# Edge features as a fourth quarter of the gathered rows, and edge loads in 125 partitions

## The edit

The edge arrays are loaded in 125 partitions of 200 edges, in one transfer each; the memsets of the tails on VectorE go, and a memset of `nat_dst` on GpSimd comes in their place. The DRAM rows become 4 parts of 32 floats (512 B) instead of 3 (384 B). The fourth part, the edge features, is written when `attN`'s rows have been gathered; `to4` copies x[src] alone; the sum and the relu come after the gather in order of dst. The second gather buffer moves into `work`, whose front the step `final(0)` uses as well.

```diff
-ER = 196
-EL = EDGES - (P - 1) * ER
-EG = 7
+EP, ER = 125, 200
+EG = 8
...
-        g4_buf = [T2[:, i * N5:(i + 1) * N5] for i in range(2)]
+        g4_buf = [T2[:, 0:N8], work[:, 0:N8]]
...
-            sp.wait_ge(tails_set, 1)
-            natural(nat_dst, dst, ids_in)
             sp.wait_ge(keys_set, 1)
+            sp.dma_start(nat_dst[0:EP, :], dst.rearrange("(p r) -> p r", r=ER)).then_inc(ids_in, 16)
+            sp.wait_ge(keys_set, 2)
             flat_keys(flat_src, src, src_in)
             flat_keys(flat_dst, dst, dst_in)
-            sp.wait_ge(tails_set, 2)
-            natural(nat_w, ew, nat_in)
-            natural(nat16, ea16, nat_in)
-            natural(nat32, ea32, nat_in)
+            sp.dma_start(nat_w, ew.rearrange("(p r) -> p r", r=ER)).then_inc(nat_in, 16)
+            sp.dma_start(nat16, ea16.rearrange("(p r) w -> p (r w)", r=ER)).then_inc(nat_in, 16)
+            sp.dma_start(nat32, ea32.rearrange("(p r) w -> p (r w)", r=ER)).then_inc(nat_in, 16)
...
-                    sp.wait_ge(act_n[(NB - 1) % 2], before["msg", 2, NB - 1].act + 1)
                     for b in range(NB):
-                        if b:
-                            sp.wait_ge(dve_n[(b - 1) % 2], before["to4", b - 1].dve + 1)
-                        edge_rows(b)
-                        sp.wait_ge(act_n[b % 2], before["to4", b].act + 2)
-                        sp.dma_start(row5.rearrange("(p m) w -> p m w", p=P)[:, b * KB * C:(b + 1) * KB * C, 0:ROW4],
+                        sp.wait_ge(act_n[b % 2], before["to4", b].act + 1)
+                        sp.wait_ge(dve_n[b % 2], before["to4", b].dve + 1)
+                        sp.dma_start(row8_block[b][:, :, 0:ROW4],
...
+            nc.gpsimd.memset(nat_dst, 0).then_inc(keys_set, 1)
...
                 if b >= 2:
-                    pool.wait_ge(act_n[1], before["from4", b - 2].act + 1)
-                    pool.wait_ge(dve_n[1], before["from4", b - 2].dve + 1)
+                    pool.wait_ge(dve_n[1], before["from4", b - 2].dve + 2)
+                elif b == 1:
+                    for l in range(2):
+                        pool.wait_ge(dve_n[l], before["final", 0, NB - 2 + (l + NB) % 2].dve + 2)
                 for i, m in tiles(b):
-                    gather(g4_buf[b % 2][:, i * ROW5:(i + 1) * ROW5], row5, jI, m, g4[b % 2])
+                    gather(g4_buf[b % 2][:, i * ROW8:(i + 1) * ROW8], row8, jI, m, g4[b % 2])
...
                 act.dma_start(rows128(attS, b), att_buf[b % 2]).then_inc(atts_out[b % 2], 16)
+                act.dma_start(row8_block[b][:, :, 3 * F:4 * F],
+                              att_buf[b % 2].rearrange("p (m w) -> p m w", w=ATT)[:, :, A32:A32 + F]).then_inc(atts_out[b % 2], 16)
...
-                act.wait_ge(dve_n[l], n.dve + 1)
-                one(nc.scalar.activation(o[:, :, 0:F], o[:, :, 0:F], ACT.Relu), l)
...
-                copy(1, HB[1].rearrange("p (m f) -> p m f", f=F), g4_buf[b % 2].rearrange("p (m w) -> p m w", w=ROW5)[:, :, 0:F])
-                for v, o in enumerate((T1, D)):
+                for v, (o, f) in enumerate(((T1, ACT.Relu), (D, ACT.Copy))):
                     wait_pe(1, n.pe + v + 1)
-                    copy(1, blk(o, b), ps[1][v][:, 0:W])
+                    one(nc.scalar.activation(blk(o, b), ps[1][v][:, 0:W], f), 1)
...
-                dve.wait_ge(ra_in, 16 * (2 * NB + b + 1))
-                one(v.tensor_tensor(r4_buf[l].rearrange("p (m w) -> p m w", w=ROW4)[:, :, 0:F],
-                                    ps[l][0][:, 0:W].rearrange("p (m f) -> p m f", f=F),
-                                    RA[:, :].rearrange("p (m w) -> p m w", w=ATT)[:, :, A32:A32 + F], ALU.add), l)
+                one(v.tensor_copy(r4_buf[l].rearrange("p (m w) -> p m w", w=ROW4)[:, :, 0:F],
+                                  ps[l][0][:, 0:W].rearrange("p (m f) -> p m f", f=F)), l)
...
-                        rows = g4_buf[b % 2].rearrange("p (m w) -> p m w", w=ROW5)
-                        v.tensor_tensor(X3[1].rearrange("p (m f) -> p m f", f=F), rows[:, :, F:2 * F], rows[:, :, 2 * F:3 * F],
-                                        ALU.add).then_inc(dve_n[1], 1)
-                        dve.wait_ge(act_n[1], n.act + 2)
+                        rows = g4_buf[b % 2].rearrange("p (m w) -> p m w", w=ROW8)
+                        for q, o in enumerate((HB[1], X3[1])):
+                            one(v.tensor_tensor(o.rearrange("p (m f) -> p m f", f=F), rows[:, :, q * F:(q + 1) * F],
+                                                rows[:, :, (3 - q) * F:(4 - q) * F], ALU.add), 1)
+                        dve.wait_ge(act_n[1], n.act + 1)
```

More of the change, by code:

```diff
@@ L50 @@
 ROW4 = 2 * F
-ROW5 = 3 * F
+ROW8 = 4 * F
 FULL = EDGES // 256
@@ L75 @@
     "mlp": (2, 1, 1, 0, 0), "edge": (5, 5, 1, 0, 0), "score": (1, 1, 0, 0, 0), "attend": (8, 0, 5, 0, 0),
-    "scale": (1, 1, 1, 0, 0), "to_row4": (2, 2, 1, 0, 0), "from_row4": (2, 3, 1, 0, 0), "final": (1, 3, 2, 0, 0),
+    "scale": (1, 1, 1, 0, 0), "to_row4": (2, 1, 1, 0, 0), "from_row4": (2, 2, 2, 0, 0), "final": (1, 3, 2, 0, 0),
 }
@@ L162, in dram @@
             return nc.dram_tensor(name, shape, dt, kind="Internal").ap()
-        attN = dram("attN", (P * ER, ATT))
+        attN = dram("attN", (EDGES, ATT))
         attS = dram("attS", (ROWS, ATT))
-        row5 = dram("row5", (ROWS, ROW5))
-        thirds = row5.rearrange("n (t f) -> (n t) f", f=F)
+        row8 = dram("row8", (ROWS, ROW8))
+        quarters = row8.rearrange("n (t f) -> (n t) f", f=F)
         table = dram("table", (ROWS, F))
@@ L194, in build @@
         work = sb("work", [P, 8 * W])
-        nat32, nat_w, nat_dst = big[:, 0:ER * F], big[:, J:J + ER], big[:, J + 256:J + 256 + ER].bitcast(I32)
+        nat32, nat_w, nat_dst = big[0:EP, 0:6400], big[0:EP, 6400:6600], big[:, 6600:6800].bitcast(I32)
         flat_src, flat_dst = (work[:, a:a + SC].bitcast(I32) for a in (3200, 3456))
@@ L198, in build @@
         nat_att = big[:, 4 * J - ER * ATT:4 * J]
-        nat16 = work[:, 0:ER * 16]
-        assert 4 * J - ER * ATT >= J + 512 and ER * 16 <= 3200 and 4224 + 2 * SC <= 7 * W
+        nat16 = work[0:EP, 0:3200]
+        assert 4 * J - ER * ATT >= 6800 and 4224 + 2 * SC <= 7 * W
         NS, NE, PF, QB = (sb(n, [P, J], U8) for n in ("not_start", "not_end", "first_seg", "last_seg"))
@@ L247, in build @@
         rowb = X3[0][0:1, 0:2 * P + 1]
-        sG, jI, home3 = (sb(n, [P, C * NT], I32) for n in ("src_id", "src_row", "home_third"))
+        sG, jI, home4 = (sb(n, [P, C * NT], I32) for n in ("src_id", "src_row", "home_quarter"))
         sU = sb("src_end", [P, C * NT], I32)
@@ L267, in build @@
         keys_set = sem("keys_set")
-        tails_set = sem("natural_tails_set")
         src_in, dst_in, ids_in = sem("src_in"), sem("dst_in"), sem("dst_ids_in")
@@ L326, in build @@
         ra_rows = RA[:, :].rearrange("p (m w) -> p m w", w=ATT)
-        N4, N5 = KB * C * ROW4, KB * C * ROW5
+        N4, N8 = KB * C * ROW4, KB * C * ROW8
         r4_buf = [T1[:, i * N4:(i + 1) * N4] for i in range(2)]
-        g4_buf = [T2[:, i * N5:(i + 1) * N5] for i in range(2)]
+        g4_buf = [T2[:, 0:N8], work[:, 0:N8]]
+        row8_block = [row8.rearrange("(p m) w -> p m w", p=P)[:, b * KB * C:(b + 1) * KB * C, :] for b in range(NB)]
         before, _ = count_steps()
@@ L407, in _ @@
                 sp.dma_start(upd.rearrange("(b p r) w -> b p (r w)", b=NB, p=P)[b], zeros).then_inc(zeroed, 16)
-                sp.dma_start(row5.rearrange("(b p r) w -> b p (r w)", b=NB, p=P)[b].rearrange("p (t q) -> p t q", t=3),
-                             zeros.rearrange("p (t q) -> p t q", t=1).to_broadcast([P, 3, W])).then_inc(zeroed, 16)
+                sp.dma_start(row8.rearrange("(b p r) w -> b p (r w)", b=NB, p=P)[b].rearrange("p (t q) -> p t q", t=4),
+                             zeros.rearrange("p (t q) -> p t q", t=1).to_broadcast([P, 4, W])).then_inc(zeroed, 16)
             with nc.allow_non_contiguous_dma(reason="end marks"):
@@ L453, in _ @@
                 sp.dma_start(attN.rearrange("(p r) w -> p (r w)", r=ER)[:, i * ER8 * ATT:(i + 1) * ER8 * ATT],
-                             nat_att[:, i * ER8 * ATT:(i + 1) * ER8 * ATT]).then_inc(attn_out, 16)
+                             nat_att[0:EP, i * ER8 * ATT:(i + 1) * ER8 * ATT]).then_inc(attn_out, 16)
             after_sort(1, 2)
@@ L458, in _ @@
             for i in range(2):
-                sp.wait_ge(atts_out[i], 16 * uses(NB + 1 - i))
+                sp.wait_ge(atts_out[i], 32 * uses(NB + 1 - i))
             def lane_done(l, n):
@@ L549, in _ @@
             assert done[0] == N_CONST
-            limit = {n: pool.to_reg(n - 1) for n in (NODES, ROWS, 3 * ROWS)}
+            limit = {n: pool.to_reg(n - 1) for n in (NODES, ROWS, 4 * ROWS)}
             def gather(o, t, index, m, signal):
@@ L571, in tiles @@
                 return [(k * C + c, c * NT + b * KB + k) for k in range(KB) for c in range(C)]
-            pool.wait_ge(ids_in, 32)
+            pool.wait_ge(ids_in, 16)
```

(20 more changed lines are left out.)

## The computation

```python
x = _layernorm(x + _L0_gnn_ref(x, edge_index, edge_attr_16, ...))   # MLP of x[dst] and edge_attr_16, summed by src
x = _layernorm(x + _L1_gnn_ref(x, edge_index, ...))                 # attention by src, 4 heads
x = _layernorm(x + _L2_gnn_ref(x, src, dst, edge_weight, ...))      # weighted x[dst], summed by src
x = _layernorm(x + _L3_gnn_ref(x, edge_attr_32, ..., edge_index))   # below
# L3: out = x, then for l in range(5): out = relu(_gine_layer(x, ...)), where
#   msg = relu(x[src] + edge_attr_32); agg = segment_sum(msg, dst)
#   h = relu(((1 + eps_l) * x + agg) @ W1_l.T + b1_l); return h @ W2_l.T + b2_l
```

## The kernel as it stood

| what | value |
| --- | --- |
| time, median of 3 (lowest to highest) | 2660.54 us (2659.81 to 2661.94) |
| the profiled execution | 2652.32 us, span 2650.5 us |
| granted TensorE clock, mean | 0.824 |
| busy: PE, DVE, ACT, POOL | 36%, 47%, 19%, 56% |
| chain that ended last | DVE 23%, PE 22%, POOL 21%, issue 11%, SP's queue 9%, ACT 7%, DMA 6% |
| gathers of `x[dst]`, first and last start | 28.0 and 273.0 us |
| gathers of `attN`, first and last start | 314.4 and 568.4 us |
| third pass of the edge rows, on the chain: first and last load start | 1599.61 and 1660.67 us |
| last scatter of layer 2's updates starts | 1652.2 us |
| gathers of the rows in order of dst, first and last start | 1677.9 and 2055.7 us |

### Profiler output for the unedited kernel

One profiled execution on the slowest core, in us unless ns is written; L12 is line 12 of the kernel. 1 busy time (PEld: TensorE's weight loads), 2 busy tenths in 40 slices (PEclk: granted clock), 3 DMA queues, 4 the chain that ended last, 5 costly groups with the idle time before them and its releaser, 6 DMA issues.

```text
span 2650.5 us, 13528 instructions
## 1 busy us (share of the span) xinstructions
PE 960.4 (36%) x3694; PEld 562.5 (21%) x3694; DVE 1243.2 (47%) x2401; ACT 514.0 (19%) x888; POOL 1473.3 (56%) x1457
## 2 busy tenths in 40 slices
PE   0100010110138666547556453526666636500000
PEld 0000000000024434312334332314444413300000
DVE  7700679778862633344642550267777662200000
ACT  0001000000013344100243231116656512200000
POOL 4777277777774472000472067520777077777777
PEclk9999999999999879767788686869888868855555
DMA  0115522220022112000112316312333100000000
GB/s 24 39 40 200 187 69 52 70 64 13 12 69 77 57 41 66 7 19 0 55 45 76 133 58 169 97 36 68 88 87 95 40 12 12 11 11 11 11 11 11
DMA packets 107127, 148.47 MB, mean 56 GB/s; under 512 B 54747, under 2 KB 74787, under 8 KB 102308
## 3 DMA queue, kind: packets, MB, share of 16 engines
q1 hardware_dynamic: 45842, 79.50, 8.8%
q0 software_dynamic: 46080, 34.22, 6.9%
q10 hardware_dynamic: 15120, 33.83, 3.6%
HBM read 80.55 MB, written 67.68 MB: 56 GB/s over the span
## 4 chain that ended last, share of the span: by engine, by line
DVE 23%; PE 22%; POOL 21%; issue 11%; SPq 9%; ACT 7%; DMA 6%; POOLq 0%; DVEq 0%; ACTq 0%
POOL out L565 15%; PE ps L865 10%; DVE rest L1303 5%; SPq L362 4%; DVE rest L1304 4%; POOL work L560 3%; DMA edge_rows<-attS 3%; SPq L380 3%; ACT big L703 3%; POOL upd L565 3%; DVE big L1599 2%; PE ps L931 2%; PE ps L928 2%; PE ps L936 2%; PE ps L977 2%
## 5 line engine op out<-in xcount | busy, mean ns | idle before, releaser
L560 POOL DMA_INDIRECT work<-table,from x132 | 147.5, 1118 | 493.9 <-SPq L501 454.5
L555 POOL DMA_INDIRECT big<-row,src_row x196 | 206.8, 1055 | 196.6 <-ACT work L653 113.0
L565 POOL DMA_INDIRECT out<-rest,src_end x196 | 203.1, 1036 | 127.0 <-DMA out<-big 64.9
L555 POOL DMA_INDIRECT big<-attN,edge_id x196 | 193.9, 989 | 101.8 <-issue 61.3
L555 POOL DMA_INDIRECT big<-in_x,src_id x196 | 200.1, 1021 | 62.6 <-issue 62.6
L555 POOL DMA_INDIRECT big<-in_x,big x196 | 186.5, 952 | 82.8 <-issue 59.5
L565 POOL DMA_INDIRECT out<-big,dst_end x196 | 193.0, 985 | 66.2 <-issue 64.7
L977 PE MATMUL ps<-ident,rest 128*128 128x128 f32 x160 | 50.3, 441 | 470.5 <-DVEq L1296 470.5
L1303 DVE TENSOR_TENSOR rest<-rest 128x128 f32<-128x128 f32 (+1 forms) x510 | 171.3, 336 | 17.6
L1304 DVE TENSOR_TENSOR rest<-rest 128x128 f32<-128x128 f32 (+1 forms) x510 | 166.1, 326 | 0.0
L1568 DVE SCALAR_TENSOR_TENSOR big<-ps,cols,work 128x896 f32<-128x896 f32 x42 | 48.3, 1151 | 216.4 <-ACT work L672 216.4
(11 more groups left out here) (315 smaller groups left out, 2510.4 us busy)
## 6 DMA issues: line engine op xcount, KB each, us to landing
edge_rows<-attS SPq DMA_DIRECT2D x21, 1134.0 KB
big<-in_x ACTq DMA_DIRECT2D x49, 256.0 KB, 3.0
out<-big ACTq DMA_DIRECT2D x49, 256.0 KB, 2.1
row<-work SPq DMA_DIRECT2D x7, 1344.0 KB
table<-work SPq DMA_DIRECT2D x21, 448.0 KB, 2.4
attN<-big SPq DMA_DIRECT2D x7, 1134.0 KB, 14.9
attS<-big ACTq DMA_DIRECT2D x7, 1134.0 KB, 4.3
work<-upd SPq DMA_DIRECT2D x14, 448.0 KB, 3.3
```

The costliest lines, as they stand in the source:

```text
L555: nc.gpsimd.indirect_dma_start(out=o, out_offset=None, in_=t, in_offset=bass.IndirectOffsetOnAxis(ap=index[:, m:m + 1], axis=0)).then_inc( ...
L560: nc.gpsimd.indirect_dma_start(out=o, out_offset=None, in_=t, in_offset=bass.IndirectOffsetOnAxis(ap=index[:, m:m + 1], axis=0), bounds_ch ...
L565: nc.gpsimd.indirect_dma_start(out=t, out_offset=bass.IndirectOffsetOnAxis(ap=index[:, m:m + 1], axis=0), in_=i, in_offset=None, bounds_ch ...
```

## A guess before measuring

SyncE's queue was taken to hold up the start, with GpSimd setting the pace once it is freed. The sum was 2660.5 - 103 - 40 + 3, about 2521 us, range 2495 to 2552 us.

## Timing with the edit

The edit saved 6.0% of the run time.

The kernel takes 2501.31 us (median of 4, 2498.65 to 2503.6) against 2660.32 us beside it (median of 4): a ratio of 0.9401, interval 0.9385 to 0.9417, or 159.0 us less.

The account below looks back on a forecast made before the run.

Parts of the forecast that it names:

- the queue at the start: Start, SyncE: two one-partition transfers take 30.11 and 86.52 us; whole rectangles remove these 117 us, VectorE's chain about 130 us sooner.
- GpSimd as the next limit: First stage: GpSimd's gathers then set the pace, through at about 790 us, so first updates start some 103 us sooner.
- the rows before layer 3: Before layer 3: without reload and relu, steps of about 12 us fall to a store of 5 to 6: 40 us gone.
- the second add on VectorE: Dense stretch behind the final step: one more add on VectorE costs some 3 us.
- the short pieces: Storing 3,584 pieces of 128 B at 70 us a block could delay attN gathers, near 2750 us; chance of slower 0.03.
- the late buffer: Second block's gather must wait for the final step, but its consumer lies behind 100 dense steps: hidden, no cost.

## Looking back

### Why the time came out so

**The main cause.** The kernel became 159 us faster mostly because two loads of edge features, of 127 partitions each, no longer run on about one DMA engine out of 16. At 27 GB/s they filled SyncE's queue until some 220 us; the weights, the zeros and the return trip of the sort stood behind them. With these two loads cut into 112 and 15 partitions and nothing else changed, the kernel took 2560.37 us instead of 2658.68, 98 us of the gain. The whole of the new loading, in 125 partitions, took 2550.89 us by itself, 107.8 us of the gain. The rest is the edge features as a fourth part of the rows, which gained 43.7 us alone.

**Right in its place, wrong in its cause: the queue at the start.** The prediction said that the two transfers into the single last partition take 30.11 and 86.52 us of SyncE's queue by themselves and that loads in whole rectangles remove them. The rows name these two transfers, but they only waited. With them left out and the 127 partitions kept, the kernel took 2662.19 us, no gain, and the waits of 30.12 and 90.02 us moved to the next two entries of the queue. With the large loads on all DMA engines the same two transfers were issued in 0.25 us each. The 125 partitions removed the last-partition transfers and the slow loads in one step, so that the forecast held in this part by luck. The figure of some 130 us by which VectorE's chain, the sort and the table behind it, should come sooner was too small for the same reason: the weights had waited as well, so that the zeros begin 168 us sooner, the sort's wait for its return trip shrank by 147 us (162.2 to 14.8), and layer 0's table stores start 148 us sooner (880.9 to 732.9).

The number of DMA engines is told by the Trainium skill, page "DMA: Bandwidth & Descriptors", section "Why a DMA increments its semaphore by 16 and not by 1": a transfer runs on the largest number up to 16 that divides the outermost dimension, other than 1, of both its sides, with 127 partitions as its example for one; by that rule 125 partitions get five. The trace agrees: the loads' share of the 16 engines, without the gathers, was 0.08 with 127 partitions and 0.32 with 125.

**Right: GpSimd as the next limit.** The prediction let VectorE's chain come 130 us sooner but the first updates only 103, since GpSimd would not be through with its gathers before about 790 us. Its last gather of x[src] started at 793.5 us, TensorE waited 55 us for it, the first updates started 99.8 us sooner (894.6 to 794.8), and they were in use 104.7 us sooner. That is also why the wrong cause did no harm to the sum: whatever the queue gave beyond that went into a wait. Two runs confirm the limit: with the loads in 125 partitions GpSimd's gathers began at 5.9 us and the kernel took 2550.89 us; with the loads cut into 112 and 15 they began at 27.4 us and it took 2560.37. The 9.5 us are about as much as the end of the gathers moved (10.6 us). The forecast did not see that the 125 partitions would also slow the last store of `attN`, on GpSimd's chain, to 9.32 us, against 4.08 us from 128 partitions in the run with 112 and 15.

**Right, a little too small: the rows before layer 3.** The seven reloads of edge rows and the relu behind them went, and 46.2 us with them, where 40 were forecast. A step was estimated at 5 to 6 us; the stretch of seven took 30.2 us, 4.3 each, as two buffers overlap their stores. With the fourth part of the rows alone the kernel took 2615.02 us, 43.7 us less, although the sort there waited 7.8 us longer for the wider table to be zeroed (170.0 instead of 162.2 us), a cost that the full change hides behind GpSimd's gathers.

**Wrong in sign, small: the second add on VectorE.** It was put down as a cost of 3 us in the dense stretch. That stretch became 8.4 us shorter. The add replaced a copy on ScalarE, and VectorE's scans wait 8.9 us for ScalarE instead of 23.4. From the first scan on, VectorE is busy 6.9 us longer and waits 14.5 us less for ScalarE, and the stretch took 7.2 us less. With the fourth part of the rows alone it took 8.8 us less from there on, but only 1.5 us less as a whole, since its front ran at a granted clock of 0.80 instead of 0.93. So the shorter wait fits the gain, but it was not tried by itself, and the clock, which differs between these executions, is not ruled out for a part of it.

**Right: no price for the short pieces and the late buffer.** Storing the fourth part in pieces of 128 B could have held up the gathers of `attN`. From first to last start these took 254.0 us before (314.4 to 568.4) and 254.0 after (272.5 to 526.5). The second gather buffer waited 2.1 us for `final(0)`.

In sum the forecast was 140 us (103 + 40 - 3) and the two traces show 153.6: 104.7 at the start, less 6.9 in the layers behind it at a lower granted clock, 46.2 before layer 3, 8.4 in the dense stretch and 1.2 at the end. The medians lie 5.4 us further apart than the traces, as the profiled execution of before is 8.0 us under its median and that of after 2.7 us.

### What to carry to other kernels

When a queue's entry shows tens of microseconds for a few kilobytes, look at what was issued ahead of it and at the DMA share of that stretch before blaming the entry; a share near 0.06 is one engine of 16. Choose a partition count with a large divisor up to 16 for every large load, even if an awkward remainder is left: 112 + 15 + 1 gave 98 us where 127 + 1 cost it. Look at the stores from the same partitions too: 125 partitions freed the queue here, and took 5 us more than 128 for a store that the next limit waits for. And once the first limit is gone, read when the next engine is through, since that, and not the length of the wait removed, sizes the gain.

### What the runs showed of the hardware

A transfer that is slow on its own DMA engine also stopped the queue that issued it. Behind two loads of 1555.8 and 3111.5 KB in 127 partitions the entries of SyncE's queue waited: the entry behind the first load 30.1 us, whether it was of 6.8 KB or, with that one left out, of 3111.5 KB; the entry behind the second 86.5 to 90.0 us; most of the weights 2 to 7 us each until about 220 us, and 0.42 us each afterwards. For the loads five DMA engines were enough: with the loads on five the zeros began at 65.5 us, with the loads on all 16 at 70.2 us in a run whose gathers began 21.5 us later, and in both GpSimd's gathers were the limit. For the last store of `attN` they were not: 988.8 KB from 125 partitions took 9.32 us, 1134.0 KB from 128 partitions 4.08 us.
